# Difference tiles of GpSimd and VectorE in turn, and GpSimd's operands two elements apart

## The edit

In the first attention GpSimd and VectorE make tiles in turn (0, 2, 4, 6 and 1, 3, 5, 7), with the two kinds in turn as well. ScalarE's tanh of a group comes behind the first tile of the next group. GpSimd, not ScalarE, makes the copies of a(t) minus its bias, two for each phase: one at the old alignment and one two elements further. The first and fourth tile of a group use the moved copy and a buffer moved by two elements. In the scan `dtx` and `h_for_pool` begin two elements further, and every second step, not every third, has its product with C on GpSimd. Small tensors are put together.

```diff
-    D_AT = (4, 5, 6, 7)
+    MOVED = 2
+    D_AT = (1, 3, 5, 7)
...
-        dp = r.sb("diff_pool", [P, NP_, 4, CH])
+        SLOT = 4 * CH + 16
+        dp = r.sb("diff_pool", [P, NP_ * SLOT])
+        atb_moved = r.sb("a_of_t_moved", [P, 2 * CH + 16])
...
+            at = i % NP_ * SLOT + (MOVED if moved(s) else 0)
+            return dp[:, at:at + 4 * CH].rearrange("p (c t) -> p c t", c=4), diff_pool, i
+
+        def moved(s):
+            return s % TPG // 2 in (0, 3)
+
+        def a_of_t_for_pool(p, s):
+            if moved(s):
+                return atb_moved[:, MOVED + p % 2 * CH:MOVED + (p % 2 + 1) * CH]
+            return atb[:, p % 2, :]
...
-            k, n = divmod(rest, 4)
+            n, k = divmod(rest, 2)
...
+                def a_of_t_sbuf(p):
+                    q, hf = divmod(p, 2)
+                    pool.wait_ge(emptied, use("a", q, 1, 1) + 1)
+                    if p >= 2:
+                        pool.wait_ge(diff_pool, (p - 1) * GPP * NP_)
+                    at, by = A[:, hf, 0, PAD + q * CH:PAD + (q + 1) * CH], bd[:, :].broadcast_to([P, CH])
+                    pool.tensor_tensor(atb_moved[:, MOVED + p % 2 * CH:MOVED + (p % 2 + 1) * CH], at, by, ALU.subtract).then_inc(atb_moved_ready, 1)
+                    pool.tensor_tensor(atb[:, p % 2, :], at, by, ALU.subtract).then_inc(atb_ready, 1)
...
                     if s % TPP == 0:
+                        a_of_t_sbuf(p)
+                        pool.wait_ge(atb_moved_ready, p + 1)
                         pool.wait_ge(atb_ready, p + 1)
...
-                    pool.tensor_tensor(out, window(s), atb[:, p % 2, :].unsqueeze(1).broadcast_to([P, 4, CH]),
+                    pool.tensor_tensor(out, window(s), a_of_t_for_pool(p, s).unsqueeze(1).broadcast_to([P, 4, CH]),
...
-                    if p + 1 < NPH and s % TPP == 26:
-                        a_of_t_sbuf(p + 1)
...
-                    if s % TPG == 6:
-                        gi = s // TPG
-                        act.wait_ge(reduced, TPG * gi + 4)
...
+                    if s % TPG == 1 and s > TPG:
+                        tanh(s // TPG - 1)
...
-        dtx = r.sb("dtx", [P, 2, HV, T])
+        dtx = r.sb("dtx", [P, 2 * HV * T + 2 * MOVED])[:, MOVED:MOVED + 2 * HV * T].rearrange("p (i h t) -> p i h t", i=2, h=HV)
...
-        EVERY, LAG = 3, 2
+        EVERY, LAG = 2, 2
...
-            hs = r2.sb("h_for_pool", [P, 2, TH])
+            hs = r2.sb("h_for_pool", [P, 2 * TH + 2 * MOVED])[:, MOVED:MOVED + 2 * TH].rearrange("p (k t) -> p k t", k=2)
```

More of the change, by code:

```diff
@@ L66, in setup_shared @@
     g.ones = r.sb("ones", [P, P])
-    g.eps = r.sb("eps", [P, 1])
-    g.early_root = r.sb("early_root", [P, 1])
+    scalars = r.sb("scalars", [P, 2])
+    g.eps, g.early_root = scalars[:, 0:1], scalars[:, 1:2]
     g.bn = r.sb("row_stats", [P, TB, 6])
@@ L345, in bond_attention @@
         hb = r.sb("half_bdo", [P, 1])
-        nbd = r.sb("minus_bd", [P, 1])
         V = r.sb("val", [P, TB, NH, HS + 1])
@@ L462, in _ @@
                     dve.tensor_scalar(hb[:, :], bdo[:, :], 0.5, None, ALU.mult)
-                    dve.tensor_scalar(nbd[:, :], bd[:, :], -1.0, None, ALU.mult)
                     dve.wait_ge(pos_ps, 1)
@@ L483, in bond_attention @@
         at_ready, atb_ready = r.sem("a_of_t_in_psum"), r.sem("a_of_t_in_sbuf")
+        atb_moved_ready = r.sem("a_of_t_moved_in_sbuf")
         filled, emptied = r.sem("ring_filled"), r.sem("ring_emptied")
@@ L509, in slot @@
         def slot(s):
-            i = s // TPG * len(D_AT) + D_AT.index(s % TPG) if s % TPG in D_AT else s // TPG * NP_ + s % TPG
-            return (dd[:, i % ND, :, :], diff_dve, i) if s % TPG in D_AT else (dp[:, i % NP_, :, :], diff_pool, i)
+            i = s // TPG * len(D_AT) + D_AT.index(s % TPG) if s % TPG in D_AT else s // TPG * NP_ + s % TPG // 2
+            if s % TPG in D_AT:
+                return dd[:, i % ND, :, :], diff_dve, i
+            at = i % NP_ * SLOT + (MOVED if moved(s) else 0)
[6 more added lines that the diff above has]
+            return atb[:, p % 2, :]
         def place(s):
@@ L841, in _ @@
                     if s % TPP == 0:
+                        a_of_t_sbuf(p)
+                        pool.wait_ge(atb_moved_ready, p + 1)
                         pool.wait_ge(atb_ready, p + 1)
                     if i >= NP_:
-                        pool.wait_ge(reduced, (i - NP_) // NP_ * TPG + i % NP_ + 1)
-                    pool.tensor_tensor(out, window(s), atb[:, p % 2, :].unsqueeze(1).broadcast_to([P, 4, CH]),
+                        pool.wait_ge(reduced, (i - NP_) // NP_ * TPG + i % NP_ * 2 + 1)
+                    pool.tensor_tensor(out, window(s), a_of_t_for_pool(p, s).unsqueeze(1).broadcast_to([P, 4, CH]),
                                        ALU.subtract).then_inc(diff_pool, 1)
@@ L853, in exps, with tanh @@
                     act.activation(E[:, :, :, :], E[:, :, :, :], ACT.Exp).then_inc(expd, 1)
[L855 to L862, removed]
+                def tanh(gi):
+                    act.wait_ge(reduced, TPG * (gi + 1) - 1)
+                    if gi >= 2:
+                        act.wait_ge(logit_done, gi - 1)
+                    act.activation(th[:, gi % 2, :], bank(2), ACT.Tanh, bias=hb[:, :], scale=0.5).then_inc(tanh_done, 1)
                 for s in range(NT):
                     p, q, hf, dg, k, n = place(s)
-                    if p + 1 < NPH and s % TPP == 26:
-                        a_of_t_sbuf(p + 1)
                     if s % TPP == 18 and p >= 1:
                         exps(p - 1)
-                    if s % TPG == 6:
-                        gi = s // TPG
-                        act.wait_ge(reduced, TPG * gi + 4)
-                        if gi >= 2:
-                            act.wait_ge(logit_done, gi - 1)
-                        act.activation(th[:, gi % 2, :], bank(2), ACT.Tanh, bias=hb[:, :], scale=0.5).then_inc(tanh_done, 1)
+                    if s % TPG == 1 and s > TPG:
+                        tanh(s // TPG - 1)
                     ge, sem, i = slot(s)
@@ L877, in _ @@
                     act.activation(ge, ge, ACT.Gelu).then_inc(gelu_done, 1)
+                tanh(NT // TPG - 1)
                 for b in range(LB):
@@ L1110, in __init__ @@
         self.cw = r.sb("cw", [P, 2, HV, KW])
-        self.cb = r.sb("cb", [P, 2, HV])
+        columns = r.sb("columns", [P, 3, 2, HV])
+        self.cb, self.bdt, self.D = columns[:, 0, :, :], columns[:, 1, :, :], columns[:, 2, :, :]
         self.wx = r.sb("wx", [P, 2, HV, NB + R1])
         self.wdt = r.sb("wdt", [R1, 2, DI])
-        self.bdt = r.sb("bdt", [P, 2, HV])
         self.A = r.sb("A", [P, 2, HV, NS])
-        self.D = r.sb("D", [P, 2, HV])
     def load(self, sp):
```

## The computation

```python
strain = disp_win - disp[:, :, :, None, :]                    # windows of 64 positions minus a(t)
bond_act = gelu(strain @ W_strain + rel_emb @ W_pos)          # the kernel's second kind (k = 1)
bond_logits = (bond_act @ W_bond)[..., 0]
damage_act = gelu(strain @ W_dmg + b_dmg)                     # the first kind (k = 0)
damage = sigmoid((damage_act @ W_dmg_out)[..., 0] + b_dmg_out[0])   # by a tanh in the kernel
weights = softmax(where(cmask, bond_logits - 10.0 * damage, -inf))
out = einsum('bntd,bntde->bnte', weights, val_win) ; return out @ W_cproj
```

```python
dA = exp(dt[..., None] * A);  dBx = (dt * x)[..., None] * Bm[:, :, None, :]
def step(h, inputs):
    dA_t, dBx_t, C_t = inputs
    h = dA_t * h + dBx_t
    return h, einsum('bdn,bn->bd', h, C_t)
```

## Baseline

| what | us |
|---|---|
| median of 3 runs | 2779.55 (2773.4 to 2785.37) |
| profiled execution, its span | 2776.39, 2774.7 |
| busy over the span: PE, DVE, ACT, POOL | 2317.3, 2186.4, 1922.7, 1079.1 |
| stretch 200 to 560 us (first attention), busy DVE, ACT, POOL | 313.79, 350.12, 355.68 |
| stretch 760 to 1180 us (scan), busy DVE, ACT, POOL | 414.00, 175.35, 384.07 |

### Its profile

One profiled execution on the slowest core, in us unless ns is written; L12 is line 12 of the kernel. 1 busy time (PEld: TensorE's weight loads), 2 busy tenths in 40 slices (PEclk: granted clock), 3 DMA queues, 4 the chain that ended last, 5 costly groups with the idle time before them and its releaser, 6 DMA issues. The chain is left out here.

```text
span 2774.7 us, 46409 instructions
## 1 busy us (share of the span) xinstructions
PE 2317.3 (84%) x19049; PEld 956.5 (34%) x19049; DVE 2186.4 (79%) x3013; ACT 1922.7 (69%) x2061; POOL 1079.1 (39%) x427
## 2 busy tenths in 40 slices
PE   4677777787857777786799988999879989999997
PEld 1122222254322322243333342333454533333334
DVE  5788989868799999977799838997650367889995
ACT  4999999942654333335599948998432369999992
POOL 5999999922059999923000500004000000000000
PEclk8899999979978889988899999999989989999999
DMA  2011111130035444411302020001010040211000
GB/s 80 1 46 46 47 46 49 53 100 2 27 108 176 167 173 166 161 24 33 86 13 30 17 39 1 13 13 43 17 43 0 17 91 17 41 33 25 17 8 24
DMA packets 67021, 145.13 MB, mean 52 GB/s; under 512 B 13639, under 2 KB 30387, under 8 KB 66096
## 3 DMA queue, kind: packets, MB, share of 16 engines
q1 hardware_dynamic: 66800, 142.06, 17.7%
HBM read 117.73 MB, written 24.10 MB: 51 GB/s over the span
## 5 line engine op out<-in xcount | busy, mean ns | idle before, releaser
L845 POOL TENSOR_TENSOR l0a_diff_pool<-l0a_A,l0a_a_of_t 128x2048 f32<-128x2048 f32 x128 | 531.8, 4201 | 30.7 <-ACT l0a_a_of_t L860 29.0
L2227 ACT ACTIVATE l2x_pT<-ps 128x1024 f32<-128x1024 f32 x512 | 470.2, 1167 | 7.1 <-PE ps L2185 7.1
L2410 ACT ACTIVATE l3he_pT<-ps 128x1024 f32<-128x1024 f32 x480 | 445.2, 1063 | 18.4 <-PE ps L2320 18.4
L785 DVE SCALAR_TENSOR_TENSOR l0a_diff_dve<-l0a_A,l0a_pos,ps 128x512 f32<-128x512 f32 x512 | 345.1, 741 | 30.6 <-PE ps L626 30.6
L1525 PE MATMUL ps<-l1s_hc,all_ident 128*128 128x512 f32 x512 | 272.9, 687 | 94.2 <-POOL l1s_hc L1475 90.5
L1466 POOL TENSOR_TENSOR l1s_dBx<-l1a_dtx,l1a_Bs 128x1024 f32<-128x1024 f32 x128 | 299.1, 2393 | 78.8 <-POOLq L1188 78.8
L2185 PE MATMUL ps<-l2m_Qs,l2m_Ks 75*32 75x512 bf16 x4096 | 274.1, 386 | 8.6 <-PEq L2733 8.6
L2320 PE MATMUL ps<-l3h_Qs,l3h_Ks 75*32 75x512 bf16 x4096 | 275.0, 384 | 7.0 <-DVE ps L2418 7.0
L2200 PE MATMUL ps<-l2x_pT,l2m_Va 128*9 128x512 f32 x2048 | 269.4, 598 | 6.4 <-ACT l2x_pT L2227 1.8
L877 ACT ACTIVATE l0a_diff_pool<-l0a_diff_pool 128x2048 f32<-128x2048 f32 x128 | 237.3, 1901 | 26.7 <-POOL l0a_diff_pool L845 26.6
L2331 PE MATMUL ps<-l3he_pT,l3h_Va 128*9 128x512 f32 x1920 | 251.4, 597 | 1.2
(11 more groups left out here) (504 smaller groups left out, 3661.0 us busy)
## 6 DMA issues: line engine op xcount, KB each, us to landing
l1a_Bs<-l1a_bc SPq DMA_DIRECT2D x64, 512.0 KB, 3.6
l1s_Cs<-l1a_bc SPq DMA_DIRECT2D x64, 512.0 KB, 4.6
l0a_band_rows<-l0a_band SPq DMA_DIRECT2D x32, 512.0 KB, 4.8
l0a_band<-l0a_exps SPq DMA_DIRECT2D x14, 512.0 KB
l2m_Ks<-l2m_parts SPq DMA_DIRECT2D x36, 128.0 KB
l2m_Qs<-l2m_parts SPq DMA_DIRECT2D x72, 64.0 KB
l3h_Qs<-l3h_parts SPq DMA_DIRECT2D x72, 64.0 KB
l0a_band<-l0a_zero SPq DMA_DIRECT2D x8, 512.0 KB, 7.3
```

Of the source, the lines that this page charges most:

```text
L785: ins = dve.scalar_tensor_tensor(out[:, c, :], src[:, c, :], pos[:, d:d + 1], bank(1), ALU.add, ALU.subtract)
L845: pool.tensor_tensor(out, window(s), atb[:, p % 2, :].unsqueeze(1).broadcast_to([P, 4, CH]), ALU.subtract).then_inc(diff_pool, 1)
L2227: act.activation(pT[:, turn % NPT, :], g.ps[:, slot * QC:(slot + 1) * QC], ACT.Exp).then_inc(expd, 1)
L2410: act.activation(pT[:, (4 * m + j) % NPT, :], g.ps[:, slot(turn)], ACT.Exp).then_inc(expd, 1)
```

## Timing with the edit

Change in run time: -1.7%.

The changed kernel takes 2731.37 us (2728.21 to 2735.17, 4 runs) against 2778.99 us before (4 runs): ratio 0.9825, 95% interval 0.9805 to 0.9845, or 47.6 us less. The profiled execution took 2728.21 us, its span is 2726.5 us.

A forecast was written before the change was run, and what follows sets the result against it. ScalarE was to become the first attention's limit, and VectorE, which set the scan's pace, to need 370 us there, with GpSimd nearer 370. About 20 us off each stage gave 2738 us, range 2722 to 2758.

The forecast's parts named there:

- All of GpSimd's tiles take 3.83 us: First attention: shifting by two elements makes the slow first and fourth tiles fast, 128 x 0.37 = 47 us less on GpSimd.
- The copies of a(t) cost GpSimd 1.15 us each: First attention: GpSimd takes over 16 copies from ScalarE, about 1.15 us each, 18 us; net, GpSimd falls by 29 us.
- ScalarE gives up its 17 us of waiting and 5 us of copies: First attention: ScalarE becomes the limit, losing 17 us of waiting for GpSimd and 5 us of copies.
- the term for the alternation: First attention: alternating tiles spare ScalarE a few us more at start and end; the moved tanh costs under 1 us.
- Some of the attention's gain is lost: First attention: with two engines so close to each other some gain is lost, so 20 us come off.
- The stage's sum of 20 us: First attention: 20 us come off in all, after waiting, copies, alternation and some loss between two close engines.
- Scan: 27 us off VectorE, 20 of them stay: Scan: 22 products leave VectorE, 27 us; GpSimd at 1.99 us an operation needs nearer 370, VectorE 370; about 20 stay.
- The other side: Scan: distance doesn't help its operands, GpSimd needs 450 us, kernel ends 35 us later, about 2815 us; slower given 0.04.

## Review

### Why the prediction was right, and where its shares were wrong

The prediction said 2738 us, from 20 us less in the first attention and 20 us less in the scan. Measured were 2731.37 us, 24.5 us less in the first attention and 18.2 us less in the scan. **The main cause of the gain is that GpSimd's two-operand instructions got a sixth shorter once their operands no longer stood zero or one elements apart (modulo four): 4.59 to 3.83 us on 2048 elements, 2.39 to 2.00 us on 1024. It became a gain only together with the new order of the tiles and the new share of the products (every second on GpSimd, not every third).** With only this distance taken back the kernel took 2831.21 us, about 100 us more than with it and 52 more than before the change. But with the order of the tiles and the share of the products as before, the distance (with the copies of a(t) on GpSimd) gave 6.4 us in the first attention and, measured apart, nothing in the scan; and the new order and share without the distance cost 8.6 and 46.7 us.

- *All of GpSimd's tiles take 3.83 us, since operands two or three elements apart (modulo four) are fast, and those zero or one apart slow.* Right: 3.83 us for each of the 128. It was read from single instructions of the trace before, whose mean of 4.20 us hid two kinds. In a kernel whose products had their first and second operand start at elements 2 and 1, and at 0 and 1, in turn, they took 2.35 and 2.00 us with the output at the same place, so it is the distance that decides.
- *The copies of a(t) cost GpSimd 1.15 us each.* They took 1.06. With them on ScalarE the first attention ended 5.1 us later.
- *With GpSimd's tiles faster, ScalarE gives up its 17 us of waiting and 5 us of copies; the alternation adds a few us at the start and the end.* **This step failed: the term for the alternation was mis-sized.** With the distance but GpSimd's four tiles ahead of VectorE's four, the scan began 6.4 us earlier than before the change; with the alternation too, 24.5 us earlier. So the alternation, with the tanh that it moves, adds 18.1 us. Without the distance, the alternation (with its late tanh and its extra copies on GpSimd) made the scan begin 8.6 us *later*. Faster tiles alone did not free ScalarE: its waits behind its first Gelu were 24.1 us before the change, 19.9 us with the distance in the old order, and 4.4 us with the alternation too. In the old order VectorE has to give four tiles in a row at ScalarE's 1.8 us each, and made one in 3.95 us where the softmax's work fell between; ScalarE waited 11.4 us for VectorE, in seven waits, and 3 x 1.86 us at the start for GpSimd, which made the first four tiles alone. GpSimd, no longer slow, spent 25 us waiting for buffers. The waits account for 15.5 of the 18.1 us. That the late tanh by itself did it is excluded: in the old order it made the scan begin 7.1 us later, in one run.
- *Some of the attention's gain is lost because two engines are so close.* Hardly any was: ScalarE's waits behind its first Gelu fell by 19.7 us, and seven copies of 0.6 us left its loop, 4.2 us. That is the 24 us. The stage's sum of 20 us came out 4.5 us short. That it came so near is in part luck: the change makes both edits at once, so it doesn't matter to the total that the gain was given to the wrong one.
- *Scan: 27 us off VectorE, 20 of them stay, because GpSimd at 2.00 us needs about as long.* Right, 18.2 us. Before, both engines were full: VectorE was busy for 395.12 and GpSimd for 392.90 of the stage's 402.0 us. Now both need 5.88 us for two steps, and 64 times that is 376 us of the stage's 383.8. With the distance but every third product on GpSimd the stage took 402.5 us, as before the change; with every second product and no distance 448.7 us. Only both make it 383.8.
- *The other side: the distance doesn't help the scan, GpSimd needs 450 us there, and the kernel ends 35 us later.* The distance did help. The price was right: without the distance the scan took 448.7 us, and the kernel, which then lacked it in the attention too, ended 52 us later than before.

The Trainium skill, in GPSIMD Engine Reference, section Elementwise — side-by-side cycle accounting, gives 4497 ns for a `tensor_tensor` addition of 2048 float32 and calls about 2.6 cycles an element the floor for two inputs, which share a read port. At its clock of 1.2 GHz that floor is about 4440 ns, an estimate from that page. The traces of this case have 4593 ns with the operands at slow distances, near the page's figure, and 3831 ns at fast ones, under the floor: the measurement decides. In Perfetto Trace Analysis, section GPSIMD Engine Instruction, it advises to time GpSimd by the spacing of starts and not by durations. Here the two differ little: the changed kernel's first two tiles start at 31.43 and 35.20 us, 3.77 us apart, with durations of 3.8 us.

Left open: by what means the distance acts, and the 2.6 us of the alternation that ScalarE's waits don't hold. That handing over in blocks of four is what makes ScalarE wait is read from the timelines; other block lengths or more buffers were not tried.

### What to carry to other kernels

Before an engine's mean is taken as its price, look at single instructions: one mean of 4.20 us was 3.83 and 4.59, and the difference was where the operands start. On GpSimd with two float32 operands, try a shift of one by two elements; it costs 8 bytes a partition where one tensor moves as a whole, and a second copy where one operand serves tiles at several distances, as a(t) does here. Then ask what sets the pace: a faster engine pays only if its work was the limit or if work is moved onto it, and where two engines feed a third in a fixed order, give it their tiles in turn rather than in blocks of four, so that neither has to keep up with it alone.

### What the runs showed of the hardware that was not expected

- GpSimd's time for two float32 operands went with the distance of their starts, first minus second, modulo four elements, in all ten pairs that were run. Each pair gives where the first and the second start, in elements: (0, 0), (1, 0), (2, 1) and (4, 0) were slow, (2, 0), (3, 0), (6, 0), (0, 1) and, with the copy and the output moved by two, (1, 2) and (0, 2) fast. The sign counts: (1, 0) is slow and (0, 1) fast. The ratio is 4.59 to 3.83 us on 2048 elements, 2.35 to 2.00 on 1024.
- ScalarE and VectorE showed nothing of the kind in what they read or wrote at the moved starts: Gelu on the moved buffers took 1901 ns as before, a scan into the moved buffer 2280 ns against 2278 before.
